# Reordered start of a vision tower kernel: x load ahead of the expert loads, w2's sum ahead of the state addition, TensorE fillers regrouped

**Profiler page.** One profiled execution on the slowest core, in us unless ns is written; L12 is line 12 of the kernel. 1 busy time (PEld: TensorE's weight loads), 2 busy tenths in 40 slices (PEclk: granted clock), 3 DMA queues, 4 the chain that ended last, 5 costly groups with the idle time before them and its releaser, 6 DMA issues.

```text
span 511.0 us, 8780 instructions
## 1 busy us (share of the span) xinstructions
PE 493.3 (97%) x2980; PEld 324.1 (63%) x2980; DVE 447.3 (88%) x881; ACT 342.9 (67%) x586; POOL 183.2 (36%) x137
## 2 busy tenths in 40 slices
PE   8789999999999999999999999999999999999993
PEld 5465666666666666666766666666666666666652
DVE  1678888989989898998989999898989899999775
ACT  1556675868677695857668586767858676665652
POOL 3220304436152443616144262515335362223133
PEclk9989999999999999999999999999999999999997
DMA  6229193957639192775819395483919366481911
GB/s 145 75 67 226 35 221 82 199 126 167 162 80 228 49 223 79 160 168 113 196 36 221 96 195 130 104 205 84 232 38 216 94 135 159 117 196 47 227 40 31
DMA packets 31067, 69.04 MB, mean 135 GB/s; under 512 B 6720, under 2 KB 10800, under 8 KB 30896
## 3 DMA queue, kind: packets, MB, share of 16 engines
q1 hardware_dynamic: 31024, 68.49, 57.9%
HBM read 60.39 MB, written 8.08 MB: 134 GB/s over the span
## 4 chain that ended last, share of the span: by engine, by line
PE 90%; DVE 2%; issue 2%; DMA 1%; ACT 1%; SPq 1%; POOL 1%; POOLq 0%; DVEq 0%; ACTq 0%
PE pZ L911 38%; PE pO L928 35%; PE pA L863 3%; PE pA L830 2%; PE pA L853 2%; PE pA L880 2%; PE pA L942 2%; DMA gbias<-gate_b 1%; PE pB L892 1%; PE pA L843 1%; PE pB L942 1%; PE pB L880 1%; PE pA L854 1%; DVE prod L679 1%; PE pO L802 0%
## 5 line engine op out<-in xcount | busy, mean ns | idle before, releaser
L503 ACT ACTIVATE hexp<-pZ,b1c 128x784 f32<-128x784 f32 x256 | 221.5, 912 | 108.9 <-PE pZ L911 108.9
L928 PE MATMUL pO<-hexp,w2s 128*64 128x392 f32 x1024 | 198.5, 503 | 0.6 <-ACT hexp L503 0.3
L911 PE MATMUL pZ<-xt,w1hi 128*128 128x392 f32 x512 | 187.8, 367 | 1.4 <-ACT xt L431 1.4
L679 DVE SCALAR_TENSOR_TENSOR prod<-pO,b2c,spread 128x392 f32<-128x392 f32 x256 | 149.8, 620 | 31.8 <-PE pO L928 30.3
L911 PE MATMUL pZ<-xt,w1lo 128*128 128x392 f32 x512 | 173.8, 340 | 0.0
L911 PEld LDWEIGHTS pZ<-xt,w1hi 128*128 128x128 f32 x512 | 96.1, 188 | 46.9 <-issue 18.3
L366 POOL TENSOR_TENSOR inv_std<-var,nhalf 112x7 f32<-112x7 f32 x48 | 82.5, 1727 | 105.3 <-DVE var L569 105.3
L928 PEld LDWEIGHTS pO<-hexp,w2s 128*64 128x64 f32 x1024 | 70.2, 136 | 75.3 <-issue 62.2
L695 DVE TENSOR_TENSOR acc<-acc,prod 128x784 f32<-128x784 f32 x111 | 111.3, 1002 | 0.1
L911 PEld LDWEIGHTS pZ<-xt,w1lo 128*128 128x128 f32 x512 | 96.4, 188 | 0.0
L379 POOL TENSOR_TENSOR h2b<-h2c,bet 112x448 f32<-112x448 f32 x15 | 18.4, 1226 | 162.3 <-DMA h2c<-h_dram 162.3
(11 more groups left out here) (114 smaller groups left out, 503.3 us busy)
## 6 DMA issues: line engine op xcount, KB each, us to landing
spread<-gates_dram SPq DMA_DIRECT2D x126, 392.0 KB, 8.9
h_dram<-h SPq DMA_DIRECT2D x16, 248.1 KB, 2.4
h2c<-h_dram SPq DMA_DIRECT2D x16, 248.1 KB, 9.0
out<-yo SPq DMA_DIRECT2D x15, 196.0 KB, 9.1
xcur<-x_in SPq DMA_DIRECT2D x16, 112.0 KB, 7.8
xcur<-x_in SPq DMA_DIRECT2D x16, 84.0 KB, 8.9
w1f<-w SPq DMA_DIRECT2D x2, 512.0 KB, 5.8
spread<-gates_dram SPq DMA_DIRECT2D x4, 196.0 KB, 3.6
```

The costliest lines, as they stand in the source:

```text
L503: nc.scalar.activation(hexp[u % RING][:, :].rearrange("p (b c) -> p b c", b=2), halves(pZ[u % 2]), ACT.Relu, bias=b1c[:, u:u + 1]).then_in ...
L679: nc.vector.scalar_tensor_tensor(out=prod[q % RING][:, b * HALF:(b + 1) * HALF], in0=halves(pO)[:, b, :], scalar=b2c[:, q:q + 1], in1=spre ...
L911: last = nc.tensor.matmul(halves(pZ[e % 2])[:, b, :], w[:, e, :], xt[par][:, b * HALF:(b + 1) * HALF], start=(k == 0), stop=(k == 1))
L928: last = nc.tensor.matmul(halves(pO)[k * D:(k + 1) * D, b, :], w2s[:, e, :], hexp[e % RING][:, b * HALF:(b + 1) * HALF], start=True, stop= ...
```

**Timings so far.**

- median of 3 runs: 513.06 us (512.98 to 513.61)
- the profiled execution's own time: 513.06 us, span 511.0 us
- TensorE matmuls busy: 493.3 us, 97%
- VectorE / ScalarE / GpSimd busy: 88% / 67% / 36%
- mean granted TensorE clock: 0.987 of full speed
- issue of the five expert loads on SyncE: from 9.92, the last one at 11.97 us
- fillers at 18.62 us (nine): 2.33 us in all
- x2's low part on VectorE: 27.29 to 27.91 us
- transposes of x2 on TensorE (seven): 29.08 to 30.39 us
- gt kept, then xt kept, on ScalarE: 30.85, then 31.30 and 31.72 us
- first expert matmul: starts at 32.20 us

**Computes.**

```python
h = tok(x)                     # 8x8 patches, 784 tokens, 64 -> 64, plus bias
h = h + rnn(layernorm(h))      # h_t = tanh(x_t W_ih + b_ih + h_{t-1} W_hh + b_hh) over the 16 steps
y = layernorm(h)
logits = y @ gate_w + gate_b                       # 16 experts
vals, idx = top_k(logits, 2); w = softmax(vals)
e = relu(y @ w1[e] + b1[e]) @ w2[e] + b2[e]        # 64 -> 128 -> 64, all 16 experts
h = h + layernorm(y + sum(w * e[idx])) * gamma + beta
```

**Patch.** Four things in the hand-written start. SyncE issues the load of x for step 3 before the expert loads. ScalarE keeps xt of step 0 before gt. VectorE sums w2 right after the variance of step 1's embedding, ahead of the first state addition, and scales step 1's embedding before it reduces the variance of step 0's mix. TensorE drops nine fillers ahead of the second turn and issues ten instead of five before the x2 turn.

```diff
@@ sync @@
             load_x(2)
+            load_x(3)
             for dst, src in expert_loads:
                 sp.dma_start(dst, src).then_inc(experts_loaded, 16)
-            load_x(3)
             keep_h2(0)
@@ scalar @@
             exp_gap(0)
+            keep_xt(0, 0)
             keep_gt(0)
-            keep_xt(0, 0)
             square_h1(2, 0)
@@ vector @@
             norm_var(EMBED, 1, 0)
+            dve.wait_ge(experts_loaded, EXPERTS_LOADED)
+            nc.vector.tensor_reduce(w2sum[:, :], w2s[:, :, :], X, ALU.add).then_inc(w2_summed, 1)
             add_state(0, 0)
+            scale_h1(1, 1)
             norm_var(MIX, 0, 1)
-            scale_h1(1, 1)
             norm_scale(MIX, 0, 1, x2[:, :, :], h2[:, :, 0:D])
...
             gate_weights(0)
             keep_h1(2, 0)
-            dve.wait_ge(experts_loaded, EXPERTS_LOADED)
-            nc.vector.tensor_reduce(w2sum[:, :], w2s[:, :, :], X, ALU.add).then_inc(w2_summed, 1)
             norm_var(EMBED, 2, 0)
@@ tensor @@
             keep_busy(4)
             hidden_turn(0)
-            keep_busy(9)
             embed_turn(1)
             recur(1)
             embed_in(2)
...
             last.then_inc(b2_turned, 1)
-            keep_busy(5)
+            keep_busy(10)
             x2_turn(0)
```

**After the run.** The edit cost 0.67% of the run time.

| | before | after |
|---|---|---|
| median of 6 runs | 513.45 us (512.98 to 513.86) | 516.93 us (515.68 to 517.75) |
| ratio, 95% interval | | 1.0067 (1.0053 to 1.0082) |
| the profiled execution: time, span | 513.06, 511.0 us | 517.41, 515.3 us |
| mean granted clock of it | 0.987 | 0.981 |

The account below looks back on a forecast made before the run. Expert matmuls fill TensorE almost without a gap, so only the first one's start, waiting for xt, counts. Fillers ending +5.1 us, less 0.4 and 0.5, put xt at +4.2; 513.06 + 4.3 = 517.4 us, range 516.2 to 518.8.

Parts of the forecast that it names:

- its own terms: On TensorE before the first expert matmul: fillers end 5.1 us later, 0.4 and 0.5 us given back, xt 4.2 us later.
- The x load holds the expert loads until about 16.05: SyncE's issue queue: x for step 3, issued at 14.94, delays bet's start from 11.97 to near 18.1.
- bet lands 3.6 us after its issue: Last expert load: lands near 21.7, the w2 sum runs to 22.9, the state addition on VectorE is 4.1 us late.
- x2's low part, forecast for about 31.8: Router's chain behind the state addition: shifts as much as that addition, from 27.91 to about 31.8.
- TensorE's work ahead of the fillers is 3 us later: Second turn, recurrence and third embedding, at half clock: fillers start near 29.7 instead of 26.58.
- The clock rises before the ten end: Ten fillers ahead of the x2 turn: end about 34.2 rather than 34.7, against 29.08 before.
- the x2 turn gives back 0.4 us at full clock: Transposes of x2 on TensorE, behind the ten fillers: run at full clock, which returns 0.4 us.
- gives back half a microsecond: Start of the first expert matmul: xt no longer stands behind gt, which returns 0.5 us.
- keeps enough slack: Gates' spread ahead of the first product: gates reach memory 5 us later, yet the spread was to cost nothing.
- The removed nine early fillers ran while TensorE waited anyway: TensorE ahead of the second turn: dropping nine fillers neither gains nor costs time; no size in the sum.

**Why the time came out as predicted, and which steps did not.**

The forecast was 517.4 us, slower, with a range of 516.2 to 518.8. Measured is 516.93 us against 513.45. The forecast started from 513.06 us, the median of three runs known then, and added 4.3; its own terms come to 4.2, and the last 0.1 has no reason in it. The median moved by 3.5 us.

The main cause is two delays in series on the way to the first expert matmul, which starts at 36.05 us instead of 32.20. The first: the load of x for step 3 waits until step 1's embedding has read its buffer, and now holds the five expert loads behind it, while the sum over w2 on VectorE, which waits for all five, stands ahead of the state addition; the addition begins at 21.95 instead of 18.81, and the fillers at 29.16 instead of 26.58. The second: ten fillers instead of five stand in TensorE's order ahead of the transposes of x2 (the x2 turn), and take 4.63 us at half clock instead of 2.50, though their operand is ready 3.05 us before they end. In the changed kernel, with the load order put back alone, the time was 514.56 us, and with the old fillers alone 514.79 (the kernel before beside them: 514.42); with both put back it was 513.46, against 516.59 us for the whole change and 514.76 for the kernel before beside it. In the traced executions the span grows, within 0.2 us, by as much as the first product of an expert's output with its gates is late: 4.3 us with the whole change, 2.1 with the old load order, 1.9 with the old fillers, 0.6 with both. In the kernel before, the x load moved alone gave 514.04 us against 514.42: late loads cost only where somebody waits.

Point by point:

- The x load holds the expert loads until about 16.05, and bet, the last of them, is issued near 18.1. Right: 16.02 and 18.07.
- bet lands 3.6 us after its issue, as before, near 21.7, and the state addition is 4.1 us late. Too large: bet took 2.7 us, and the addition was 3.14 us late. This term was mis-sized by 1.0 us. By then w1 had long landed, and of the large loads only those of x and of w2 were issued shortly before bet; that this is why it was quicker is argued, not shown. x2's low part, forecast for about 31.8, was done at 30.74. The Trainium skill, in "DMA: Bandwidth & Descriptors", section "Anatomy of one DMA — SWDGE (gpsimd) path", gives a fixed cost of about 2.0 us to a DMA that GpSimd issues, and the rest to its bytes. The loads here are issued by SyncE. The 8 KB of b1c, the first expert load, landed after 2.1 us in the changed kernel, near that figure, and after 4.0 us in the kernel before, where it was issued while w1 was still on its way.
- TensorE's work ahead of the fillers is 3 us later, at half clock, and the fillers start near 29.7. Nearly right, 29.16: 2.58 us late instead of 3.1. The second turn (the transposes of step 1's embedding) began only 1.86 us late (23.34 against 21.48), less than the state addition, since its scaling now stands ahead of the variance of step 0's mix; the way from there to the fillers, all of it at half clock, took 5.82 us instead of 5.10.
- The clock rises before the ten end, near 34.2, and the x2 turn gives back 0.4 us at full clock. This step failed in the profiled execution: all ten ran at half clock until 33.79, the seven transposes too, and the clock rose near 35. That they ended before 34.2 all the same comes from their earlier start and from ten at half clock taking 4.63 us, less than the 5.0 that twice the 2.50 of five had given. In a second trace of the same kernel the ten took 4.39 us and the turn ran at full clock. So neither course is fixed. The Trainium skill, in "TensorE: Matmul & The Clock Gate", section "What's actually happening", warns that the number of matmuls run at the low clock differs from run to run of one kernel; the fillers of this case agree: ten took 4.63 and 4.39 us in two executions of the changed kernel, and 3.89 us with the fillers alone changed.
- xt, the operand of the first expert matmul, kept ahead of gt, the gates, gives back half a microsecond. Right, even somewhat more: the fillers end 4.71 us later and the first expert matmul starts 3.85 us later, 0.86 us given back.
- The gates' spread over the partitions, through DRAM, keeps enough slack. This step failed: gt, kept behind xt, is written 5.04 us later (35.89 against 30.85), and the first product waited for its spread and began 4.32 us late, 0.47 more than the expert matmuls. The new order of xt and gt gave half of its gain back here. From the first expert matmul to the first product it took 6.92 to 6.94 us in the three traces with gt kept first, and 6.93, 7.16, 7.39, 7.45 and 7.53 us in the five with xt kept first. The profile names the spread as what ended the wait at 7.16 and 7.39 alone, so why it is long in the last two stays open.
- The removed nine early fillers ran while TensorE waited anyway. Right in the changed kernel: with them put back the later fillers start at 29.29 instead of 29.16. In the kernel before, with them out and ten instead of five later on, the later fillers started 0.33 us late. And where the clock was low early, in a trace of the changed kernel with load order and fillers of before, they took 4.21 us and held the second turn, so the step does not hold in every execution.

The errors had opposite signs: the fillers ended 0.4 us earlier than forecast (33.79, not 34.2), the x2 turn gave nothing back (0.4 forecast) but the xt order 0.86 (0.5 forecast), and the spread added 0.47 that was not in the sum. So the forecast of 4.3 us is that of the profiled pair (511.0 to 515.3) partly by this cancelling, which is luck; the medians moved by 3.5 us and, in a later comparison on another chip, by 1.8 us.

The size of the loss is not one number. The changed kernel kept its time (516.93 and 516.59 us); the kernel before ran from 512.87 to 517.27 us in the later comparison, and its four longest executions (516.84 to 517.27) had a mean granted clock of 0.972 to 0.976, its three shortest 0.988. No execution of the changed kernel was below 0.980. That the long ones are executions in which the nine early fillers ran at half clock and held the second turn is argued from the one trace with the nine at 4.21 us, not shown by a trace of the kernel before.

**What to carry to other kernels.**

Before a wait is moved to an earlier place, look at what the waited-for transfers stand behind in their own issue queue: a load that itself waits for a free buffer belongs behind those that are needed first, and the same reordering cost nothing (514.04 against 514.42 us) as long as nobody waited early. Filler matmuls that are to keep the clock up stand in TensorE's order like any others. Count them at half clock against the time at which the next real operand is ready: here it was ready at 30.74 us, and the fillers ended at 33.79. Where two results leave one engine in sequence, follow both to their users: of the 0.86 us won by xt, 0.47 was lost by gt's spread.

**What the runs showed that I had not expected.**

- When TensorE's clock falls and rises differs between executions of nearly the same start. Half clock (0.50, 1.2 GHz) began near 23.5 us in the kernel before. In the changed kernel, where TensorE idled from 18.8 to 23.3, it began near 21 us in one trace and near 23 in the other; in the changed kernel with load order and fillers of before it held from before 18 us to 25. The times scatter by as much as the differences looked for here. The 23 later runs of the kernel before spread over 4.4 us, the 12 of the changed kernel beside them over 1.24 us.
- What is left of the change without the x load and the fillers (w2 sum early, step 1 scaled earlier, xt ahead of gt) was faster than the kernel before, 513.46 against 514.76 us, ratio 0.9977 (0.9957 to 0.9998). Which of the three does it was not separated, the interval nearly reaches no change, and the traced execution does not show a gain.
